# GpSimd's weighing made per half of the heads in a linear-attention query stage, and head maxima summed as a 33rd column

## The edit

GpSimd's multiply and its addition of halves are made per half of the heads, and stand between the two halves' additions of squares. The sums of squares go to a new tile `shift` with 33 columns per head; VectorE writes the head's maximum to the 33rd, and one sum over 33 columns gives `off`, where there had been a sum and an addition. ScalarE copies the key totals, once per batch, where VectorE did. VectorE's order of the rest is kept.

```diff
@@
-        diag = t.sb("diag", [P, 2, HEADS // 2])
-        hmax = t.sb("hmax", [P, 2, HEADS // 2])
+        shift = t.sb("shift", [P, 2, HEADS // 2, DH // 2 + 1])
...
@@ VectorE, largest(n, u)
-                nc.vector.tensor_reduce(hmax[:, u, :], pD[u][:].rearrange("p (h m) -> p h m", m=M), AX.X, MAX).then_inc(dash_max, 1)
+                nc.vector.tensor_reduce(shift[:, u, :, DH // 2], pD[u][:].rearrange("p (h m) -> p h m", m=M), AX.X, MAX).then_inc(dash_max, 1)
@@ VectorE, offset(n, u)
                 dve.wait_ge(sq_halved, k + 1)
-                nc.vector.tensor_reduce(diag[:, u, :], sq[:, u, :].rearrange("p (h k) -> p h k", k=DH)[:, :, 0:DH // 2], AX.X, ADD).then_inc(sq_summed, 1)
-                dve.wait_ge(sq_summed, k + 1)
                 dve.wait_ge(dash_max, k + 1)
                 wait_free(dve, arg_ready, k)
-                nc.vector.tensor_tensor(off[:, u, :], hmax[:, u, :], diag[:, u, :], ADD).then_inc(off_ready, 1)
+                nc.vector.tensor_reduce(off[:, u, :], shift[:, u, :, :], AX.X, ADD).then_inc(off_ready, 1)
@@ VectorE, normalise(n)
-                dve.wait_ge(w_halved, n + 1)
+                dve.wait_ge(w_halved, n * 2 + 2)
...
-                if n % JT == JT - 1 and n + 1 < TILES:
-                    nc.vector.tensor_copy(wsum[:, :, M // 2], kst[:, n // JT + 1, :]).then_inc(kst_kept, 1)
@@ GpSimd, halve(n, u)
                 pool.wait_ge(q_squared, k + 1)
+                wait_free(pool, off_ready, k)
                 heads = sq[:, u, :].rearrange("p (h k) -> p h k", k=DH)
-                nc.gpsimd.tensor_tensor(heads[:, :, 0:DH // 2], heads[:, :, 0:DH // 2], heads[:, :, DH // 2:DH], ADD).then_inc(sq_halved, 1)
+                nc.gpsimd.tensor_tensor(shift[:, u, :, 0:DH // 2], heads[:, :, 0:DH // 2], heads[:, :, DH // 2:DH], ADD).then_inc(sq_halved, 1)
+
+            def weigh_keys(n, u):
+
+                b, cols, heads = n // JT, slice(u * 512, (u + 1) * 512), slice(u * HEADS // 2, (u + 1) * HEADS // 2)
+                pool.wait_ge(exp_ready, n * 2 + u + 1)
+                pool.wait_ge(ksb_loaded[b % 2], 16 * (b // 2 + 1))
+                wait_free(pool, w_halved, n, per=2, depth=1)
+                nc.gpsimd.tensor_tensor(weigh[:, cols], qf[:, n % 3, cols], ksb[:, b % 2, cols], MUL).then_inc(weighed, 1)
+                pool.wait_ge(weighed, n * 2 + u + 1)
+                wait_free(pool, den_ready, n, depth=1)
+                parts = weigh[:, cols].rearrange("p (h m) -> p h m", m=M)
+                nc.gpsimd.tensor_tensor(wsum[:, heads, 0:M // 2], parts[:, :, 0:M // 2], parts[:, :, M // 2:M], ADD).then_inc(w_halved, 1)
@@ GpSimd, body
-                if inside(it, TILES):
-                    halve(it, 0)
-                    halve(it, 1)
-                n = it - 1
-                if inside(n, TILES):
-                    b = n // JT
-                    pool.wait_ge(exp_ready, n * 2 + 2)
-                    pool.wait_ge(ksb_loaded[b % 2], 16 * (b // 2 + 1))
-                    wait_free(pool, w_halved, n, depth=1)
-                    nc.gpsimd.tensor_tensor(weigh[:], qf[:, n % 3, :], ksb[:, b % 2, :], MUL).then_inc(weighed, 1)
-                    pool.wait_ge(weighed, n + 1)
-                    wait_free(pool, den_ready, n, depth=1)
-                    heads = weigh[:].rearrange("p (h m) -> p h m", m=M)
-                    nc.gpsimd.tensor_tensor(wsum[:, :, 0:M // 2], heads[:, :, 0:M // 2], heads[:, :, M // 2:M], ADD).then_inc(w_halved, 1)
+                for u in range(2):
+                    if inside(it, TILES):
+                        halve(it, u)
+                    if inside(it - 1, TILES):
+                        weigh_keys(it - 1, u)
@@ ScalarE
-                wait_free(act, sq_summed, k)
+                wait_free(act, sq_halved, k)
...
+            def key_totals(b):
+
+                act.wait_ge(pre, KST_MADE)
+                if b:
+                    act.wait_ge(den_ready, b * JT)
+                nc.scalar.activation(wsum[:, :, M // 2], kst[:, b, :], ACT.Copy).then_inc(kst_kept, 1)
+
             def body(it, par, pair):
                 if inside(it, TILES):
                     square(it, 0)
+                if par == 0 and inside(pair - 1, BATCH):
+                    key_totals(pair - 1)
```

More of the change, by code:

```diff
@@ L754, in queries_phase @@
         ks_stored, ksb_loaded = t.sem("ks_stored"), [t.sem(f"ksb_loaded{i}") for i in range(2)]
-        (q_ready, q_squared, sq_halved, sq_summed, dash_ready, dash_max, off_ready, arg_ready, exp_ready) = (
-            t.sem(n) for n in ("q_ready", "q_squared", "sq_halved", "sq_summed", "dash_ready", "dash_max", "off_ready", "arg_ready", "exp_ready"))
+        (q_ready, q_squared, sq_halved, dash_ready, dash_max, off_ready, arg_ready, exp_ready) = (
+            t.sem(n) for n in ("q_ready", "q_squared", "sq_halved", "dash_ready", "dash_max", "off_ready", "arg_ready", "exp_ready"))
         (weighed, w_halved, den_ready, rden_ready, qn_ready, qn_turned, qn_kept) = (
@@ L763, in queries_phase @@
         ident = w["ident"]
+        KST_MADE = 9
         ksd = weigh[:, 0:2 * BATCH * PAIRS].rearrange("p (k a) -> p k a", a=2)
@@ L774, in _ @@
             for b in range(BATCH):
-                wait_free(sp, weighed, b, per=JT)
+                wait_free(sp, weighed, b, per=2 * JT)
                 sp.dma_start(ksb[:, b % 2, :], rows[b:b + 1, :].broadcast_to([P, HM])).then_inc(ksb_loaded[b % 2], 16)
@@ L799, in _ @@
                                            EPS_KERN, None, MUL))
-            c.wait()
-            nc.vector.tensor_copy(wsum[:, :, M // 2], kst[:, 0, :]).then_inc(kst_kept, 1)
+            assert c.k == KST_MADE
             def largest(n, u):
```

## The program it belongs to

```python
def _softmax_kernel_feats(data, proj, is_query):
    dn = 1.0 / jnp.sqrt(jnp.sqrt(jnp.float32(data.shape[-1])))
    ratio = 1.0 / jnp.sqrt(jnp.float32(proj.shape[0]))
    data_dash = jnp.einsum('bnhd,md->bnhm', data * dn, proj)
    diag = jnp.sum(jnp.square(data), axis=-1, keepdims=True) * (dn * dn) / 2.0
    if is_query:
        mx = jnp.max(data_dash, axis=-1, keepdims=True)
    ...
    return ratio * (jnp.exp(data_dash - diag - mx) + EPS_KERN)
...
num = jnp.einsum('bnhm,bhmd->bnhd', qf, kv)
den = jnp.einsum('bnhm,bhm->bnh', qf, jnp.sum(kf, axis=1))
attn = num / den[..., None]
```

## Where the time went without the edit

| what | before |
|---|---|
| median of 3 runs | 778.55 us |
| the profiled execution's own time | 782.13 us |
| its span, core 0, the slowest | 780.2 us |
| spans of cores 0 to 3, granted clock | 772.8 to 780.2 us, 0.777 to 0.785 |
| spans of cores 4 to 7, granted clock | 769.5 to 776.1 us, 0.868 to 0.880 |
| L819 `off` on VectorE, 128x8, x64 | 47.1 us, 735 ns each |
| L835 `qn` on VectorE, 128x1024, x32 | 46.3 us, 1446 ns each |
| L895 `weigh` on GpSimd, 128x1024, x32 | 75.9 us, 2373 ns each |
| L899 `wsum` on GpSimd, 128x512, x32 | 41.7 us, 1305 ns each |
| L883 halves of the squares on GpSimd, 128x256, x64 | 47.5 us, 744 ns each |

### Profiler output for the unedited kernel

How to read it: one execution, slowest core, us unless ns; L and a number is a source line. 1 busy time by engine, 2 the same in 40 slices (tenths; PEclk the granted TensorE clock), 3 DMA queues, 4 the chain that set the end, 5 groups by cost and what they waited for, 6 DMA issues and landing times. The chain is left out here.

```text
span 780.2 us, 12660 instructions; the slowest of 8 cores (769.5 to 780.2 us)
## 1 busy us (share of the span) xinstructions
PE 702.3 (90%) x4102; PEld 573.4 (73%) x4102; DVE 600.6 (77%) x1616; ACT 369.7 (47%) x680; POOL 418.8 (54%) x472
## 2 busy tenths in 40 slices
PE   5789999999996899999999999869999998738888
PEld 4656566666763688788888888759899987237778
DVE  1578888888864899999999999747866645797841
ACT  3346565555543555555555555355667541211220
POOL 2345555646452666767676767514666422276640
PEclk8789998888888788988888888858888887555555
DMA  7200000000001000100010000030000000000000
GB/s 188 78 0 2 1 0 1 2 0 1 0 1 57 29 28 28 50 34 28 28 55 29 28 28 28 1 123 1 1 1 3 1 1 1 1 0 1 5 5 7
DMA packets 13652, 17.05 MB, mean 22 GB/s; under 512 B 1890, under 2 KB 10772, under 8 KB 13460
## 3 DMA queue, kind: packets, MB, share of 16 engines
q1 hardware_dynamic: 13588, 16.25, 6.5%
HBM read 15.92 MB, written 0.33 MB: 21 GB/s over the span
## 5 line engine op out<-in xcount | busy, mean ns | idle before, releaser
L883 POOL TENSOR_TENSOR qry_sq<-qry_sq 128x256 f32<-128x256 f32 x64 | 47.5, 744 | 76.7 <-ACT qry_sq L926 68.9
L1023 PEld LDWEIGHTS qry_pO<-w_G,qry_qnT 128*128 128x128 f32 x512 | 73.3, 222 | 5.8 <-ACT qry_qnT L947 3.2
L556 POOL TENSOR_TENSOR key_half<-key_sq 128x256 f32<-128x256 f32 x64 | 46.8, 731 | 56.1 <-ACT key_sq L679 55.5
L895 POOL TENSOR_TENSOR qry_weigh<-qry_qf,qry_ksb 128x1024 f32<-128x1024 f32 x32 | 75.9, 2373 | 0.2 <-ACT qry_qf L932 0.2
L1023 PE MATMUL qry_pO<-w_G,qry_qnT 128*128 128x128 f32 x512 | 73.8, 307 | 2.4 <-ACT qry_qnT L947 2.4
L932 ACT ACTIVATE qry_qf<-qry_qf 128x512 f32<-128x512 f32 x64 | 40.4, 631 | 74.9 <-DVE qry_qf L823 74.7
L616 PE MATMUL key_pG<-key_arg,w_h 128*128 128x512 f32 x128 | 69.9, 674 | 1.6 <-ACT key_arg L685 1.6
L1892 PE MATMUL exp_pW<-exp_wb,exp_onee 128*128 128x16 f16 x512 | 49.2, 245 | 12.0 <-DVE exp_onee L1710 6.9
L442 DVE TENSOR_REDUCE key_rmax<-key_pD 128x1 f32<-128x512 f32 x64 | 43.9, 686 | 20.4 <-PE key_pD L88 19.3
L1892 PEld LDWEIGHTS exp_pW<-exp_wb,exp_onee 128*128 128x128 f16 x512 | 48.9, 229 | 13.1 <-DVE exp_onee L1710 7.1
L926 ACT ACTIVATE qry_sq<-qry_pK 128x512 f32<-128x512 f32 x64 | 37.5, 588 | 36.3 <-PE qry_pK L88 36.1
(11 more groups left out here) (307 smaller groups left out, 2000.3 us busy)
## 6 DMA issues: line engine op xcount, KB each, us to landing
qry_ksb<-ks_rows SPq DMA_DIRECT2D x16, 512.0 KB, 3.6
w_x<-in_L_attn_x SPq DMA_DIRECT2D x4, 512.0 KB, 8.2
w_wq<-in_L_ffn_w_q SPq DMA_DIRECT2D x1, 1024.0 KB, 7.8
w_G<-in_L_attn_Wk SPq DMA_DIRECT2D x1, 512.0 KB, 3.1
w_G<-in_L_attn_Wq SPq DMA_DIRECT2D x1, 512.0 KB, 5.8
w_G<-in_L_attn_Wv SPq DMA_DIRECT2D x1, 512.0 KB, 7.3
set_wo<-in_L_attn_Wo SPq DMA_DIRECT2D x1, 512.0 KB, 9.8
w_down<-in_L_ffn_down_embed SPq DMA_DIRECT2D x1, 512.0 KB, 5.7
```

The lines of the kernel that those rows point to most:

```text
L556: nc.gpsimd.tensor_tensor(half[:, u, :, :], heads[:, :, 0:DH // 2], heads[:, :, DH // 2:DH], ADD).then_inc(sq_halved, 1)
L883: nc.gpsimd.tensor_tensor(heads[:, :, 0:DH // 2], heads[:, :, 0:DH // 2], heads[:, :, DH // 2:DH], ADD).then_inc(sq_halved, 1)
L895: nc.gpsimd.tensor_tensor(weigh[:], qf[:, n % 3, :], ksb[:, b % 2, :], MUL).then_inc(weighed, 1)
L1023: last = nc.tensor.matmul(pO[:, 0, 0:D], qnT[:, p, :], kv[:, b, p, :], start=(p == 0), stop=(p == PAIRS - 1))
```

## Forecast, written ahead of the run

The prediction took TensorE's granted clock to bound the query stage, with VectorE's load partly a stall. From 778.55 us it took 1.5 us for TensorE's idle time and 1.8 us at the stage's end: 775.2 us, range 767 to 781.

## Timing with the edit

New time over old: 0.954, so faster.

| | before | after |
|---|---|---|
| median | 778.88 us (4 runs, 778.0 to 780.07) | 743.59 us (4 runs, 743.17 to 744.91) |
| ratio | 1 | 0.954, 95% interval 0.9523 to 0.9556 |
| query stage on core 4, first to last square | 255.5 us (236.0 to 491.5) | 223.5 us (236.4 to 459.9) |
| the same on core 0 | 242.3 us (246.2 to 488.5) | 223.4 us (238.0 to 461.4) |

The change made the kernel 4.6% faster; 775.2 us had been forecast.

A forecast was written before the change was run, and what follows sets the result against it.

The forecast's parts named there:

- The hold: VectorE's 8-column addition, 0.17 us alone, takes 1.08 under GpSimd's 2.37 us multiply; 64 of them lose 36 us in all.
- about 1.1 us of each tile: Query stage, VectorE: addition turned into a sum's column and 16 copies moved to ScalarE free about 1.1 us per 7.8 us tile.
- I read the granted clock as the real bound: the less TensorE idles, the less it is granted.: Steady query stage: cores 4 and 0 do nearly the same work, 33.0 and 32.4, so TensorE's granted clock is the bound.
- Little of it lies on the path. On core 0 TensorE has no idle time to win from 340 us on.: Query stage: little of VectorE's freed time shortens the kernel; on core 0 TensorE idles 2.2 us in 260 to 300 us.
- I count 1.5 us there and in the next stretch: Core 0, 260 to 300 us and the next stretch: 1.5 us gained, since part returns as a lower clock.
- The end of the stage, 1.8 us by the halves.: Query stage's last tile: multiply and addition run as halves, the first under the second half's exponential, saving about 1.8 us.
- The way to be slower.: Second half's squares wait on GpSimd behind half-instructions, delaying VectorE's shift; 0.3 us in each of 32 tiles gives 788 us.

## Afterwards

### Why the prediction was wrong

**What made the kernel faster.** VectorE added the head maxima to the sums of squares, 8 columns, 64 times. This addition reads two tiles in SBUF, and whenever GpSimd was in its 2.37 us multiply it did not end before the multiply did (31 times of 64 on core 4, and 6 times more behind GpSimd's addition of squares): on core 4 it took 0.88 us on average instead of 0.17, 45 us in all. VectorE bounded the stage (39.0 of 40 us busy), and TensorE waited behind it. With nothing changed but the form of this operation, a sum over two columns in its place, the kernel took 737.3 us against 779.5 beside it: more than the whole change gave (743.6 against 778.9).

**The hold was seen rightly.** The prediction had the addition at 0.17 us alone and 1.08 us under the multiply, 36 us lost on core 0 in all, and that sums are not held. The runs agree: 0.17 us for a sum over two columns inside the multiply, 0.42 us for the one over 33. Its "about 1.1 us of each tile" was a little small: the change takes away the whole addition and not only its wait, 2 x 0.735 = 1.5 us a tile on core 0.

**The step that failed: "I read the granted clock as the real bound: the less TensorE idles, the less it is granted."** It came from two stretches whose products agreed, 0.91 x 36.21 = 33.0 and 0.81 x 40.00 = 32.4. After the change the product is 37.9 to 38.0 (as many us busy of 40, at 1.00) on every core, and with only the form of the addition changed 38.7 to 39.4. Two points had been made a law. They had two causes. On core 4 the clock was 1.00 and dipped to 0.50 (1.2 GHz) after TensorE had idled 1.9 us behind a held addition, so the lower mean was a consequence of the hold and went with it; on cores 0 to 3 it stood mostly at 0.81 in that execution, in the key stage too, which the change does not touch (0.83 on average from 100 to 220 us, where cores 4 to 7 had 1.00).

**"Little of it lies on the path. On core 0 TensorE has no idle time to win from 340 us on."** That was true of core 0 in that one execution. Of seven later executions of the kernel before, six had mean granted clocks of 0.868 to 0.880 on all cores and one had 0.802 to 0.820 on cores 4 to 7; the six took 778.5 to 781.4 us, the one 778.6. So the kernel's time did not hang on the 0.81. Nor did the spans of the profiled execution: core 0 took 7.1 us longer than core 4 in the key stage (195.4 against 188.3) and 9.1 us longer in the feed-forward stage (101.6 against 92.5), and 13.2 us less in the query stage. Core 4 had shown what did: VectorE busy 39.04 of 40 us with a fuller clock, and a span only 5 us shorter. Its stage gained 32.0 us (255.5 to 223.5), core 0's 18.9 us (242.3 to 223.4), and core 0 gained more in stages that the change does not touch, where its clock was 1.00 instead of mostly 0.81: 7.0 us in the key stage (195.4 to 188.4) and 11.6 in the feed-forward stage (101.6 to 90.0), by the first and last activation of each. The term "I count 1.5 us there and in the next stretch" stood against 32.0 us on core 4. No run shows the changed kernel on a core at 0.81, so what the change is worth there stays open.

The Trainium skill, "TensorE: Matmul & The Clock Gate", section "Seeing it yourself", describes a peak-current limiter that takes a whole die to 13/16 of the clock once a third core on it runs dense matmuls, and holds it there while the load lasts. The 0.81 on cores 0 to 3 agrees with that level, and that it takes a die at a time. That three busy cores trip it does not agree with the runs here: with eight cores, TensorE busy 37.9 to 39.4 of 40 us and more work done than before by the products above, the clock was 1.00 on all of them.

**The end of the stage, 1.8 us by the halves.** On core 0, for which it was counted, the term came to nothing: from the last square to the feed-forward stage's first activation it took 25.9 us before and after. Core 4 took 28.5 us before and 25.9 after, which looks like the forecast. But with whole tiles and only the form of the addition changed it took 25.4 us, and with the halves alone 27.1, so most of this gain came with the end of the hold and not by the halves. The forecast had also priced half an instruction at half the time (1.2 and 0.65 us); unheld, the halves took 1.29 and 0.73.

**The way to be slower.** The squares of the second half did come to wait behind the first half's weighing, and VectorE waited for them 9.0 us in 155 on core 4, but without the halves it was already 6.8 us. The halves did cost something, and more by another way: the change without its halves took 736.4 us, so they cost 7.2 us. Two half instructions take longer than a whole one, 2 x 1.29 against 2.39 us for the multiply and 2 x 0.73 against 1.28 for the addition of halves, and this makes 0.38 of the 0.47 us that GpSimd's work per tile rose by (5.98 to 6.45 us), until it was as full as TensorE. VectorE's scaling `qn`, which reads two SBUF tiles as well, now meets the half instructions: `qn` rose from 1.23 to 1.63 us, while GpSimd's waits for it hardly grew (0.84 to 0.93 us a tile). How the 7.2 us divide between these was not tested. Alone, with the addition still there, the halves had gained 17 us (762.5 against 779.5), since a held addition waits for a half as long an instruction. The same part helps or hurts by whether the hold that it shortens is still there. The 33rd column and the copies on ScalarE, put on top of the addition's other form, were worth 0.9 us, within the spread.

### What to carry to other kernels

Look for tiny VectorE instructions with a mean time far above their shortest: one of 8 columns at 0.7 us on average and 0.17 us at best is held and not at work, and another form of the operation (a sum over adjacent columns, or an operand in PSUM) may be free of it where a shorter neighbour only eases it. Before TensorE's clock is taken as a bound, compare the cores with the fuller clock and stages that the change leaves alone, and look at what TensorE did just before the clock fell. When the cause of a hold is removed, try again the parts that were there to soften it: splitting an instruction in two is not free.

### What the runs showed of the hardware that was not expected

- Cores whose TensorE stood at 0.81 went through the query stage faster than those at 0.91: 242.3 us on core 0 against 255.5 on core 4. The other cores agree, 241.1 to 242.3 us on cores 0 to 3 and 255.0 to 255.5 on cores 4 to 7. On core 0 the addition was held for less, 731 against 984 ns on average in 300 to 480 us, though nearly as often (35 times against 37 of 64). That the slower matmuls moved the addition to a later point of the multiply is argued from these rows and was not tested.
- A 16-column copy between two SBUF tiles on VectorE was held as well, though it has one input: 0.70 us in the kernel before on core 4 and 1.25 us with the halves alone, against 0.17 us free. It began while GpSimd's addition of squares or half multiply ran, 14 of 15 times before and all 15 times with the halves alone, and ended 0.04 us after that instruction. On ScalarE it took 0.22 us.
- Cutting a GpSimd instruction in two costs time by itself: 2 x 1.29 us for two multiplies of 512 columns against 2.39 us for one of 1024, and 2 x 0.73 us for two additions of 256 columns against 1.28 us for one of 512.
- A higher load of TensorE, 38.7 to 39.4 us of 40 on eight cores, ran at a clock of 1.00, while a lower one, 36.2 us on core 4, had dips to 0.50.
